# Self-attention's opening: three groups of output-weight products as three fp32r products of high and low parts, four heads side by side

### Which function is being tuned?

```python
b, t, _ = h.shape                                  # 2048 tokens of 512 in all
q = (h @ wq_comp @ wq_up).reshape(b, t, 16, 128).transpose(0, 2, 1, 3)
q = rmsnorm(partial_rope(q, cos, sin), q_norm_w)
k = rmsnorm(partial_rope(h @ wk, cos, sin), k_norm_w)
v = h @ wv
scores = einsum('bhtd,bsd->bhts', q, k) * scale    # window of 128 keys, causal
probs = softmax(concatenate([scores, sink], -1))
attn = einsum('bhts,bsd->bhtd', probs[..., :t], v)
x = attn.transpose(0, 2, 1, 3).reshape(b, t, 4, 512)
x = einsum('btgi,gio->btgo', x, out_w1).reshape(b, t, 2048)
return x @ out_w2                                  # out_w2: 2048 x 512
```

### What was edited?

For groups 0, 1 and 2 the raw weights of each k are split as well: ACT rounds `w1_raw` and `w2_raw` of that k to fp32r (`w1_hi`, `w2_hi`, kept in the buffers of `aT` and `qT`), DVE subtracts (the low parts stand in places of `w12_hi` and `w12_lo` of the group that follows), and TensorE makes three fp32r matmuls of each float32 one. The loop over k is now the outer one, with four heads side by side in four banks. A group's products all stand in one step: -8, -6, -4 and -2. Group 3 stays in float32, but all four heads stand in step -2 with k outside. ACT and DVE split group 0 ahead of everything else, group 1 in step -7 and group 2 in step -5, each behind the step's `split_part`.

```diff
+        def merged_group(c):
+            return (c + 8) // 2 if c in (-8, -6, -4, -2) else None
         def merged_heads(c):
-            return range(4) if c == -8 else range(2 * (c + 9), 2 * (c + 9) + 2) if -8 < c < -1 else []
+            g = merged_group(c)
+            return [] if g is None else range(G1 * g, G1 * g + G1)
+        w1_hi = [x for b in (aT_hi, aT_lo) for x in (b[:, 0, :], b[:, 1, :])]
+        w2_hi = [b[:, k].rearrange("p a n -> p (a n)") for b in (qT_hi, qT_lo) for k in range(2)]
...
+            def split_raw(g):                                   # ACT
+                for k in range(DC):
+                    if g:
+                        act.wait_ge(w12_in[g % 2], 32 * max(g - 1, 1))
+                        if k < DC - 1:
+                            act.wait_ge(raw_used, (DC - 1) * (g - 1) + k + 1)
+                        else:
+                            act.wait_ge(w12_made, G1 * g)
+                    else:
+                        act.wait_ge(w12_chunk_in[k], 32)
+                    act.activation(w1_hi[k], w1_raw[:, g % 2, k, :], ACT.Copy).then_inc(raw_hi_ready, 1)
+                    act.activation(w2_hi[k], w2_raw[:, g % 2, k, :], ACT.Copy).then_inc(raw_hi_ready, 1)
+            split_raw(0)
...
                 for m in {-7: (0, 1, 2), -4: (3, 4), -3: (5, 6)}.get(c, ()):
                     split_part(m)
+                if c in (-7, -5):
+                    split_raw(merged_group(c + 1))
...
+            def split_raw(g):                                   # DVE, called at the same places
+                for k in range(DC):
+                    n = 2 * (DC * g + k)
+                    dve.wait_ge(raw_hi_ready, n + 1)
+                    dve.tensor_tensor(out=w12_hi[:, G1 * (g + 1) + k, :], in0=w1_raw[:, g % 2, k, :], in1=w1_hi[k].bitcast(F32), op=ALU.subtract)\
+                        .then_inc(raw_lo_ready, 1)
+                    dve.wait_ge(raw_hi_ready, n + 2)
+                    dve.tensor_tensor(out=w12_lo[:, G1 * (g + 1) + k, :], in0=w2_raw[:, g % 2, k, :], in1=w2_hi[k].bitcast(F32), op=ALU.subtract)\
+                        .then_inc(raw_lo_ready, 1)
...
             for c in CS:                                        # TensorE
-                if c == -8:
+                g = merged_group(c)
+                if g is not None:
                     for k in range(DC):
-                        pe.wait_ge(w12_chunk_in[k], 32)
-                        for m in merged_heads(c):
-                            last = pe.matmul(merge_bank(m), w1_raw[:, 0, k, m * P:(m + 1) * P], w2_raw[:, 0, k, :],
-                                             start=(k == 0), stop=(k == DC - 1))
+                        if g < GROUPS - 1:
+                            pe.wait_ge(raw_lo_ready, 2 * (DC * g + k + 1))
+                        else:
+                            pe.wait_ge(w12_in[g % 2], 32 * (g - 1))
+                        for j in range(G1):
+                            m = G1 * g + j
+                            if k == 0 and g:
+                                pe.wait_ge(w12_lo_ready, m - G1 + 1)
+                            if g == GROUPS - 1:
+                                last = pe.matmul(merge_bank(m), w1_raw[:, g % 2, k, j * P:(j + 1) * P], w2_raw[:, g % 2, k, :],
+                                                 start=(k == 0), stop=(k == DC - 1))
+                                if k == DC - 1:
+                                    last.then_inc(w12_made, 1)
+                                continue
+                            last = three(merge_bank(m), w1_hi[k][:, j * P:(j + 1) * P], w12_hi[:, G1 * (g + 1) + k, j * P:(j + 1) * P], w2_hi[k],
+                                         w12_lo[:, G1 * (g + 1) + k, :], k == 0, k == DC - 1)
                             if k == DC - 1:
                                 last.then_inc(w12_made, 1)
+                        if k < DC - 1 and g < GROUPS - 1:
+                            last.then_inc(raw_used, 1)
...
-                for m in merged_heads(c) if c > -8 else []:
-                    g, j = divmod(m, G1)
-                    pe.wait_ge(w12_in[g % 2], 32 * max(g - 1, 1))
-                    if m >= 4:
-                        pe.wait_ge(w12_lo_ready, m - 3)
-                    for k in range(DC):
-                        last = pe.matmul(merge_bank(m), w1_raw[:, g % 2, k, j * P:(j + 1) * P], w2_raw[:, g % 2, k, :],
-                                         start=(k == 0), stop=(k == DC - 1))
-                    last.then_inc(w12_made, 1)
```

More of the change, by code:

```diff
@@ L221, in phase_self_attention @@
         w12_in = [sem(f"w12_in{j}") for j in range(2)]
+        raw_hi_ready, raw_lo_ready, raw_used = sem("raw_hi_ready"), sem("raw_lo_ready"), sem("raw_used")
         w12_chunk_in = [sem(f"w12_chunk_in{k}") for k in range(DC)]
@@ L479, in _ @@
             dve.memset(f_clip[:, :], MAGIC + 1.0).then_inc(const_ready, 1)
+            def split_raw(g):
[7 more added lines that the diff above has]
+                        .then_inc(raw_lo_ready, 1)
+            split_raw(0)
             dve.wait_ge(const_in, 96)
@@ L681, in _ @@
                             if k == DC - 1:
                                 last.then_inc(w12_made, 1)
+                        if k < DC - 1 and g < GROUPS - 1:
+                            last.then_inc(raw_used, 1)
+                if c == -8:
                     pe.wait_ge(const_in, 96)
                     pe.wait_ge(round_ready, 3)
-                for m in merged_heads(c) if c > -8 else []:
-                    g, j = divmod(m, G1)
-                    pe.wait_ge(w12_in[g % 2], 32 * max(g - 1, 1))
-                    if m >= 4:
-                        pe.wait_ge(w12_lo_ready, m - 3)
-                    for k in range(DC):
-                        last = pe.matmul(merge_bank(m), w1_raw[:, g % 2, k, j * P:(j + 1) * P], w2_raw[:, g % 2, k, :],
-                                         start=(k == 0), stop=(k == DC - 1))
-                    last.then_inc(w12_made, 1)
```

### What does the profiler show before the change?

How to read it: one execution, slowest core, us unless ns; L and a number is a source line. 1 busy time by engine, 2 the same in 40 slices (tenths; PEclk the granted TensorE clock), 3 DMA queues, 4 the chain that set the end, 5 groups by cost and what they waited for, 6 DMA issues and landing times. The chain is left out here.

```text
span 1665.7 us, 24074 instructions
## 1 busy us (share of the span) xinstructions
PE 1562.7 (94%) x7520; PEld 1075.2 (65%) x7520; DVE 1211.1 (73%) x2377; ACT 1215.8 (73%) x2020; POOL 1270.2 (76%) x1135
## 2 busy tenths in 40 slices
PE   8999989999999988999999999999999878999996
PEld 3577777787787755666566666666556425666664
DVE  2489978878777756777877788777777556777765
ACT  2354567777445435999999999989999926877875
POOL 0387777787777724899999899889999928888880
PEclk9999999999999999999999999999999999999999
DMA  7223243342200005110312032102201230010000
GB/s 252 94 81 86 90 134 121 110 121 89 102 20 8 32 22 167 39 45 23 108 39 63 18 108 56 33 19 53 63 13 69 89 114 1 27 39 27 32 14 26
DMA packets 57167, 110.22 MB, mean 66 GB/s; under 512 B 9229, under 2 KB 13581, under 8 KB 56657
## 3 DMA queue, kind: packets, MB, share of 16 engines
q1 hardware_dynamic: 55488, 107.64, 21.1%
q10 hardware_dynamic: 1552, 1.04, 0.2%
HBM read 71.23 MB, written 18.88 MB: 54 GB/s over the span
## 5 line engine op out<-in xcount | busy, mean ns | idle before, releaser
L1373 POOL TENSOR_TENSOR x_p_lo<-x_p,x_p_hi 128x1024 fp32r<-128x1024 f32 x256 | 606.0, 2393 | 77.8 <-ACT x_p_hi L1165 58.3
L1304 DVE TENSOR_REDUCE x_maxes<-x_ps_a 128x1 f32<-128x1024 f32 x252 | 307.6, 1221 | 143.1 <-PE x_ps_a L1458 140.3
L1136 ACT ACTIVATE x_p<-x_ps_b,x_any_valid 128x1024 f32<-128x1024 f32 x256 | 284.5, 1111 | 46.0 <-PE x_ps_b L1438 40.2
L1165 ACT ACTIVATE x_p_hi<-x_p 128x1024 fp32r<-128x1024 f32 x256 | 271.1, 1059 | 6.0
L1438 PE MATMUL x_ps_b<-x_Q,x_K 100*128 100x512 f32 x512 | 216.5, 504 | 26.0 <-ACT x_p L1136 23.4
L1491 PE MATMUL x_ps_o<-x_p_hi,x_V 128*96 128x512 f32 x512 | 208.6, 407 | 3.0 <-POOL x_p_lo L1373 3.0
L1492 PE MATMUL x_ps_o<-x_p_lo,x_V 128*96 128x512 f32 x512 | 202.3, 395 | 0.0
L1458 PE MATMUL x_ps_a<-x_K,x_Q 99*128 99x512 f32 x504 | 165.1, 409 | 8.2 <-DVE x_maxes L1304 4.7
L1438 PEld LDWEIGHTS x_ps_b<-x_Q,x_K 100*128 100x128 f32 x512 | 86.7, 192 | 124.5 <-ACT x_p L1136 70.7
L440 ACT ACTIVATE a_aT_hi<-a_ps_a 128x512 fp32r<-128x512 f32 x64 | 38.2, 597 | 169.4 <-PE a_ps_a L723 146.4
L1458 PEld LDWEIGHTS x_ps_a<-x_K,x_Q 99*128 99x128 f32 x504 | 89.7, 190 | 47.0 <-DVE x_maxes L1304 20.8
(11 more groups left out here) (262 smaller groups left out, 4026.2 us busy)
## 6 DMA issues: line engine op xcount, KB each, us to landing
shared<-in_L_ffn_w_gate SPq DMA_DIRECT2D x16, 512.0 KB, 4.4
shared<-in_L_ffn_w_up SPq DMA_DIRECT2D x16, 512.0 KB, 4.1
shared<-in_L_ffn_w_down SPq DMA_DIRECT2D x16, 512.0 KB, 4.4
shared<-in_ctx SPq DMA_DIRECT2D x8, 1024.0 KB, 8.2
x_scratch<-rows SPq DMA_DIRECT2D x31, 256.0 KB, 2.0
x_Q<-x_q_hi SPq DMA_DIRECT2D x112, 64.0 KB, 2.0
shared<-in_L_attn_out_w SPq DMA_DIRECT2D x6, 1024.0 KB, 7.7
ffn_quant<-shared SPq DMA_DIRECT2D x24, 256.0 KB, 4.6
```

Source lines behind the costliest of these rows:

```text
L1136: act.activation(p[:, v % 3, :, :], ps_b[:, :, :], ACT.Exp, scale=any_valid[:, b % 2:b % 2 + 1]).then_inc(exp_ready, 1)
L1165: act.activation(p_hi[:, r], p[:, v % 3], ACT.Copy).then_inc(hi_ready, 1)
L1304: dve.tensor_reduce(out=maxes[:, c % 2, 32 * r + 3:32 * r + 4], in_=scores_bank(n)[:, :, :], axis=mybir.AxisListType.XY, op=ALU.max).then_ ...
L1373: pool.tensor_tensor(out=p_lo[:, v % 3], in0=p[:, v % 3], in1=p_hi[:, r].bitcast(F32), op=ALU.subtract).then_inc(lo_ready, 1)
```

### How fast was the old version?

| what | us |
|---|---|
| median of 3 runs (1671.96 to 1673.38) | 1672.13 |
| profiled execution, its own time | 1667.56 |
| its span | 1665.7 |
| PE (TensorE matmul) busy | 1562.7 (94%) |
| DVE / ACT / POOL busy | 1211.1 / 1215.8 / 1270.2 |
| group 0's products: first matmul starts | 7.47 |
| group 1's products: first matmul starts | 23.22 |
| tile 0's projection: first matmul starts | 36.99 |
| last bank of group 1: ACT's high part starts | 37.59 |

### What was predicted before the run?

TensorE was taken to bound the opening, TensorE and POOL what follows. A second query product 3.4 us later plus 2 us for a lower clock made 5.4 us, giving 1677.5 us, range 1673 to 1682.

### What happened to the run time?

Run time went up by 0.54%.

| | before | after |
|---|---|---|
| median of 18 runs each (us) | 1672.59 (1668.28 to 1680.58) | 1682.56 (1676.33 to 1687.63) |
| ratio of the times, 95% interval | | 1.0054 (1.0041 to 1.0067) |
| the same in us (times 1672.59) | | +9.0 (+6.9 to +11.2) |
| profiled execution, its own time / span | 1667.56 / 1665.7 | 1679.12 / 1677.2 |
| PE / DVE / ACT busy | 1562.7 / 1211.1 / 1215.8 | 1563.5 / 1224.5 / 1229.4 |

The changed kernel is slower, by half a per cent. Where it lost the time is seen in the opening. The first fence is the timeline of TensorE in the changed kernel (start us, us, engine, line, operation, tiles, records; in brackets the idle time ahead of the row and what ended it). The rows at 56.03 and 76.07 answer to the earlier trace rows, the distance between those at 45.10 and 45.33 to the fp32r products of the earlier trace rows.

A forecast was written before the change was run, and what follows sets the result against it.

The forecast's parts named there:

- That TensorE sets the order until the second query product: Opening, 7.5 to 67.93 us: TensorE hardly stops, so the change is counted by the start of the second query product.
- that a delay there reaches the end: Behind the second query product: TensorE and POOL are nearly full, so its 3.4 us delay carries to the end.
- That sixteen float32 products of a group shrink from 13.7 to 11.1 us: Groups 0 to 2 on TensorE: three fp32r matmuls take 0.70 us against 0.86, saving 2.6 us a group.
- That group 1 starts near 27.5: Opening: ACT evicts four heads, normalizes tile 0 and splits three parts first; group 1 ends near 38.6, against 36.99.
- where 2 were forecast: Start of the opening: group 0 starts some 2 us later, but ends near 22.5 us against 23.2 before.
- That in step -3 the first query product waits about 3.7 us: Step -3: TensorE stands still about 3.7 us while ACT and DVE evict group 2, normalize tile 1 and split parts.
- That group 2 follows the projection nearly at once: Opening, group 2 on TensorE: starts almost without a wait and ends near 52.4 us, against 53.23 before.
- The 2 us for the clock: Opening: two new holes can lower TensorE's clock (0.72 over 18 us seen after holes of 1 to 2 us); 2 us added.
- The sum, 3.4 us of delay and 2 for the clock: Whole kernel: second query product near 71.3 us, 3.4 later, plus 2 us for the clock, 5.4 in all.
- The way to no change: First attention steps: TensorE's idle 4.6 us swallow the delay and the clock holds, about 1672 us; same 0.18, faster 0.08.

### Why was the prediction right in its sense and too low in its size?

The forecast was 5.4 us slower (1677.5 against 1672.13), with a range of 0.9 to 9.9; measured was 9.0 (6.9 to 11.2). The sense was right, and the size was near the upper end of the range, because the cost of the lower clock was put too low and one wait was left out.

The main cause: the new order of steps takes work from under TensorE. Ahead of tile 0's transposition, of groups 1 and 2 and of the first query product it waits for ACT and DVE: four holes, 9.3 us idle in all. Behind two of them, the 2.93 us ahead of group 1 (with the hole of 1.48 us shortly before) and the 3.41 us ahead of the first query product, it ran at 1.2 GHz for a while, which cost another 4.5 us; behind the 1.51 us ahead of group 2 it did not. Against that stand 7.6 us that the fp32r products saved.

The new order without any fp32r product took 1.0061 (1.0041 to 1.0081) of the time before, as much as the whole change with 1.0054 (1.0041 to 1.0067). It had the first and the last hole alone, and its second query product started at 75.35 us, 7.4 later than before and 0.7 earlier than with the change. So the order costs the time, and the split products use up what they save: by a later start, by the two holes ahead of groups 1 and 2, in which TensorE waits for their low parts, and by the lower clock in group 1.

The balance, at the start of the second query product, from which the attention runs on unchanged: it moved from 67.93 to 76.07 us, +8.1. Group 0 started 1.2 us later (8.63 against 7.47). The four holes, from start to start of the work on either side, take 10.0 (1.64, 3.13, 1.67 and 3.59). The lower clock takes 4.5. Three groups of products at the full clock are shorter by 2.7, 2.5 and 2.5 (group 1, which ran in part at the lower clock, is taken to save what group 2 saved): 7.6. The sum is 1.2 + 10.0 + 4.5 - 7.6 = 8.1. All runs together give +9.0 us (+6.9 to +11.2).

Point by point:

- That TensorE sets the order until the second query product, and that a delay there reaches the end: right. The first output product came 8.1 us later, the last of self-attention 9.4, the end 9.0 over all runs.
- That sixteen float32 products of a group shrink from 13.7 to 11.1 us: right. Group 2 took 11.3 us.
- That group 1 starts near 27.5, because ACT first evicts, normalizes and splits the small weights: right, 26.91. Group 0 started 1.2 us late where 2 were forecast, and ended at 21.7 in place of 22.5.
- That in step -3 the first query product waits about 3.7 us: right, 3.6 from start to start. With two heads of group 3 put back into that step, the hole went, and the kernel took 1.0021 (1.0004 to 1.0039) of the time before.
- That group 2 follows the projection nearly at once: wrong. There is a third hole of 1.5 us, since DVE still evicts group 1 and does tile 1's statistics when the split could start.
- The 2 us for the clock: mis-sized, the larger miss. They stood beside a mean clock of 0.72 in the first attention steps and were not worked out from it. It is 4.5 us. Group 1 took 14.1 us in place of 11.3, and what follows the last hole lost another 1.7. With idle matmuls in the holes the granted clock stayed at 1.00 and the stretch from group 1 to the second query product went from 49.2 to 44.7 us.
- The sum, 3.4 us of delay and 2 for the clock, 5.4 in all: the second query product came 8.1 later. The difference is 2.5 for the clock and 1.4 for the third hole, less 0.6 for group 1's earlier start and 0.6 in the stretch behind group 2. That the last two went the other way was luck.
- The way to no change, that idle time in the first attention steps swallows the delay: it didn't. That stretch has 13.38 us busy of 18 and a clock of 0.72 before and after, 8 us apart.

Splitting ahead of the small weights, beside two heads of group 3 in step -3, brought the second query product to 67.96 us and the time to 1.0004 (0.9989 to 1.0019). So the loss was one of order (of group 3's heads and of the splits), and the products in three parts are worth no measurable time here once it is mended.

On the two rates: fp32r matmuls of 512 columns started 0.43 us apart at a granted clock near 0.5 and 0.23 apart at 1.00. The Trainium skill, in "TensorE: Matmul & The Clock Gate", section "Back-to-back issue gap", states N / 1.2 ns for the gap of an isolated matmul in the slow state and N / 2.4 + 2.5 ns in the fast one, an estimate of 427 and 216 ns for 512 columns. The trace, in which the matmuls stand in a stream, agrees with the first; at the second, 232 ns was measured, and that counts here.

### What carries over to other kernels?

Where engines walk the same list of steps in order, regrouping work on the busiest engine moves what used to hide the waits of the others: list, for every step that loses its work, what the engine then waits for. Price a hole by its length and by the lower clock behind it; here 9.3 us of idle time brought 4.5 us more. A product made a fifth cheaper was worth nothing here, as its operands needed passes on engines that at that moment still emptied the banks of the last one.

### What was not expected of the hardware?

- The clock can fall after the work has come back. With two heads of group 3 put back into step -3 and the raw weights split first, TensorE had holes of 1.5 and 1.1 us; its fp32r matmuls started again at 25.41, at first 0.24 apart (25.75 and 25.99), then 0.43 apart from 26.22 to 29.21.
- At the very start TensorE also works at the lower rate (0.43 us between fp32r matmuls from 9.23 to 11.79 us after the change), but the granted clock of the stretch from 7.5 to 21.7 us reads 1.00. The distance of the starts tells it, the column doesn't.
- One execution says little of a few microseconds far behind a change. With the raw weights split first, the first output product came at 94.3 us, as before, and the runs agree with before; yet the profiled execution's span was 1672.8 us against 1665.7.
